# Projections in halves of 256 columns and some weighed values head by head: 1,280 TensorE instructions in every two slots

**Profile.** How to read it: one execution, slowest core, us unless ns; L and a number is a source line. 1 busy time by engine, 2 the same in 40 slices (tenths; PEclk the granted TensorE clock), 3 DMA queues, 4 the chain that set the end, 5 groups by cost and what they waited for, 6 DMA issues and landing times.

```text
span 534.7 us, 19049 instructions; the slowest of 8 cores (527.5 to 534.7 us)
## 1 busy us (share of the span) xinstructions
PE 488.9 (91%) x7480; PEld 408.3 (76%) x7480; DVE 417.7 (78%) x720; ACT 425.1 (80%) x918; POOL 308.1 (58%) x288
## 2 busy tenths in 40 slices
PE   4667999999999999999989989998999798989996
PEld 1446888988888898889888878887898687845555
DVE  3877899998999999999989998998799544443442
ACT  2464799887888889888888888986888576699994
POOL 6575687674886668865778656887354000006630
PEclk9968999999999999999999999998999999999998
DMA  7747322543235442345423454234532200000000
GB/s 200 180 98 180 95 69 75 131 129 95 66 90 150 139 99 72 97 120 140 112 75 90 118 134 112 71 89 117 140 95 58 66 2 2 0 2 1 0 2 11
DMA packets 28280, 47.09 MB, mean 88 GB/s; under 512 B 5152, under 2 KB 7072, under 8 KB 28192
## 3 DMA queue, kind: packets, MB, share of 16 engines
q1 hardware_dynamic: 28192, 45.87, 32.3%
HBM read 20.29 MB, written 0.13 MB: 38 GB/s over the span
## 4 chain that ended last, share of the span: by engine, by line
PE 71%; DVE 12%; issue 9%; ACT 8%; DMA 1%; DVEq 0%; SPq 0%; ACTq 0%
PE ps_s L412 7%; PE ps_f L430 7%; PE ps_f L453 5%; PE ps_gg L420 4%; DVE products L1063 4%; PE ps_s L390 4%; PE ps_gg L328 4%; PE ps_gg L330 3%; PE ps_gg L329 3%; PE ps_gg L400 3%; PE ps_o L367 3%; PE ps_gg L367 3%; PE ps_f L466 3%; PE ps_o L328 2%; PE ps_s L538 2%
## 5 line engine op out<-in xcount | busy, mean ns | idle before, releaser
L1369 POOL TENSOR_TENSOR qk<-qk,rnorm 128x512 f32<-128x512 f32 x96 | 98.3, 1043 | 105.0 <-ACT rnorm L755 104.9
L1363 POOL TENSOR_TENSOR qk<-products 128x512 f32<-128x512 f32 x96 | 122.0, 1281 | 12.3 <-DVE products L1063 12.2
L1063 DVE TENSOR_TENSOR products<-ps_gg,table 128x1024 f32<-128x1024 f32 x71 | 84.4, 1214 | 0.0
L704 ACT ACT_TABLE_LOAD x53 | 68.0, 1283 | 1.7 <-PEq L1481 0.7
L1382 POOL TENSOR_TENSOR v_block<-v_block 128x514 f32<-128x514 f32 x21 | 24.3, 1156 | 75.1 <-ACT v_block L879 73.9
L1069 DVE TENSOR_REDUCE norm<-square 128x8 f32<-128x512 f32 x96 | 65.1, 679 | 1.2 <-ACT square L746 0.4
L1343 POOL TENSOR_TENSOR w_split<-raw,w_split 128x512 fp32r<-128x512 f32 x36 | 46.1, 1283 | 13.7 <-ACT w_split L728 13.7
L412 PE MATMUL ps_s<-v_block,pT 128*32 128x128 f32 x1536 | 47.1, 274 | 0.0
L412 PEld LDWEIGHTS ps_s<-v_block,pT 128*32 128x32 f32 x1536 | 40.4, 110 | 8.4 <-issue 8.0
L430 PE MATMUL ps_f<-oT,tail 128*128 128x128 f32 x384 | 46.8, 275 | 0.0
L746 ACT ACTIVATE square<-ps_gg 128x512 f32<-128x512 f32 x71 | 42.2, 595 | 4.6 <-PE ps_gg L330 4.6
(11 more groups left out here) (245 smaller groups left out, 1218.0 us busy)
## 6 DMA issues: line engine op xcount, KB each, us to landing
v_block<-v SPq DMA_DIRECT2D x144, 128.0 KB, 2.4
raw<-in_wqkv SPq DMA_DIRECT2D x42, 256.0 KB, 4.3
tail<-in_tail SPq DMA_DIRECT2D x24, 272.0 KB, 3.9
v_block<-v SPq DMA_DIRECT2D x84, 64.0 KB, 2.0
v_block<-v_block SPq DMA_DIRECT2D x2, 512.0 KB, 12.3
qks<-in_qks SPq DMA_DIRECT2D x6, 128.0 KB, 4.3
tail<-in_last SPq DMA_DIRECT2D x4, 176.0 KB, 3.3
rope<-in_rope SPq DMA_DIRECT2D x1, 512.0 KB, 8.4
```

What stands on the lines that cost most here:

```text
L704: nc.scalar.preload_act_table_set(name)
L1063: nc.vector.tensor_tensor(products[:, c, :, :].rearrange("p k (h e) -> p k h e", e=E), heads(bank_of(s, c)).unsqueeze(1).to_broadcast([P, ...
L1363: nc.gpsimd.tensor_tensor(split(qk[:, c, :]), split(products[:, c, 0, :]), split(products[:, c, 1, :])[:, :, ::-1, :], ALU.add).then_inc(a ...
L1369: nc.gpsimd.tensor_tensor(part, part, rnorm[:, s % 2, c, :].unsqueeze(2).to_broadcast([P, 8, E]), ALU.mult).then_inc(scaled[c], 1)
```

**Timings so far.**

| | before |
|---|---|
| time, median of 3 runs (lowest to highest) | 538.75 us (538.04 to 539.78) |
| the profiled execution | 536.43 us, span 534.7 us |
| spans of the eight cores | 527.5 to 534.7 us |
| TensorE matmuls | 488.9 us busy (91%), 7480 |
| TensorE weight loads | 408.3 us busy (76%), 7480 |
| VectorE | 417.7 us (78%) |
| ScalarE | 425.1 us (80%) |
| GpSimd | 308.1 us (58%) |
| instruction queues: packets, MB | q8: 61, 1.00; q14: 27, 0.22 |
| the chain that ended last | TensorE 71%, VectorE 12%, issue 9%, ScalarE 8% |

**Task.**

```python
def attn_layer(x, Wqkv, qs, ksc, Wo):
    qkv = x @ Wqkv                           # 128 channels to 3 * 1024
    q, k, v = jnp.split(qkv, 3, -1)          # 16 heads of 64
    ...
    q = l2norm(q) * qs
    k = l2norm(k) * ksc
    ...                                      # rotary tables on q and k
    sim = jnp.einsum('bhwie,bhwje->bhwij', bq, bk2) * QK_SCALE   # windows of 32, each with the one before
    sim = jnp.where(mask, -jnp.finfo(sim.dtype).max, sim)
    attn = jax.nn.softmax(sim, -1)
    out = jnp.einsum('bhwij,bhwje->bhwie', attn, bv2)
    ...
    return out @ Wo
for i in range(DEPTH):                       # DEPTH = 6
    x = attn_layer(shift_tokens(x), Wqkv[i], q_scale[i], k_scale[i], Wo[i]) + x
    x = ffn_layer(shift_tokens(x), ln_g[i], ln_b[i], W1[i], b1[i], W2[i], b2[i]) + x
```

**Change tried.** In every slot from the third on, some chunks of the projection are written in two halves of 256 columns: the two value chunks in even slots, the four query and key chunks in odd slots. A chunk in halves takes six matmuls in place of three. In odd slots the values of the first three pairs of heads are weighed with one matmul for each head and window, of 64 columns, in place of one for each pair and window. This adds 18 projection matmuls and 24 weighing matmuls (12 products in two parts each) in two slots, each with its weight load: 84 instructions. By the count in the change's title a pair of slots then has 1,280 instructions, its waits among them. What is computed, and the semaphores, stay as they were.

```diff
+IN_HALVES = 3
...
                     g, part = claim((PROJECTS if s else FIRST)[c], read, s + 1), slice(c * CHUNK, (c + 1) * CHUNK)
-                    nc.tensor.matmul(g, xs_high[:, s % 2, :], weights(s, 0)[:, part], start=True, stop=False)
-                    nc.tensor.matmul(g, xs_high[:, s % 2, :], weights(s, 1)[:, part], start=False, stop=False)
-                    nc.tensor.matmul(g, xs_low[:, s % 2, :], weights(s, 0)[:, part], start=False, stop=True).then_inc(projected[c], 1)
+                    n = CHUNK // 2 if s > 1 and (s % 2 == 0) == (c >= 4) else CHUNK
+                    for lo in range(0, CHUNK, n):
+                        own, dst = slice(part.start + lo, part.start + lo + n), g[:, lo:lo + n]
+                        nc.tensor.matmul(dst, xs_high[:, s % 2, :], weights(s, 0)[:, own], start=True, stop=False, skip_group_check=n < CHUNK)
+                        nc.tensor.matmul(dst, xs_high[:, s % 2, :], weights(s, 1)[:, own], start=False, stop=False, skip_group_check=n < CHUNK)
+                        last = nc.tensor.matmul(dst, xs_low[:, s % 2, :], weights(s, 0)[:, own], start=False, stop=True, skip_group_check=n < CHUNK)
+                    last.then_inc(projected[c], 1)
...
                     values = v_block[:, s % 2].rearrange("p w (z j e) -> p w j z e", z=2, e=E)
                     for pair in range(4 * g, 4 * g + 4):
-                        for w in range(WINDOWS):
-                            last = nc.tensor.matmul(heads(ps_s[W * w:W * w + W, P * pair:P * pair + P]), pT[:, pair, W * w:W * w + W], values[:, w, pair, :, :],
-                                                    start=True, stop=True, tile_position=(0, W * w), skip_group_check=True)
+                        n = 1 if s % 2 and pair < IN_HALVES else 2
+                        for z in range(0, 2, n):
+                            for w in range(WINDOWS):
+                                last = nc.tensor.matmul(heads(ps_s[W * w:W * w + W, P * pair + E * z:P * pair + E * (z + n)]), pT[:, pair, W * w:W * w + W], values[:, w, pair, z:z + n, :],
+                                                        start=True, stop=True, tile_position=(0, W * w), skip_group_check=True)
                     last.then_inc(weighed[g], 1)
```

**Estimate beforehand.** The prediction took TensorE, busy 91% of the span, to bound the 24 slots. From 538.75 us it took off 9 us of late packets and added a price of 4.5 us: about 534 us, range 527 to 545 us.

**Effect.** The kernel now needs 1.6% less time.

The changed kernel takes 529.69 us (median of nine runs), the kernel before 537.47 us over the ten runs that it has by now. The ratio is 0.9844, with a 95% interval from 0.9814 to 0.9874: 1.56% less, 8.4 us of 537.5. Two executions of the changed kernel, of 587.8 and 547.5 us, had one die at a lower granted clock and are left out of the ratio, as is one of 557.9 us of the kernel before beside the experiments.

A forecast was written before the change was run, and what follows sets the result against it.

The forecast's parts named there:

- The gain: TensorE's 12.0 us of issue waits before score products and projections are late instruction packets; about 9 us comes back.
- Where the ends would lie: With 1,280 instructions per two slots, packet boundaries return to two places, near the middle and near the start of the scores.
- The price: Added projection matmuls cost about 0.02 us each, 3.5 us over eleven pairs; with 1 us for weighing, 4.5 us.
- The weighing: Twice as many matmuls of 64 columns take hardly longer: below 0.1 us per two slots, 1 us in all.
- The way to the other side: Boundary fixed at a bad place breaks one score block in each of twelve pairs, 18 us; about 549 us; slower 0.29.

**Why the direction was right and the size was not.**

**The main cause.** TensorE's instructions come in packets of 256, and the score products, 128 matmuls with their loads in about 1.5 us, use them up faster than the next packet comes. In the kernel before, every third slot had a packet end about 200 instructions into the 256 of its score products, and there TensorE mostly stood until the next packet had come. In the traces of the eight cores 39 such blocks of score products were broken by a stop of over 0.5 us, 8.4 us per core. In the changed kernel, 1,280 instructions in two slots are five packets, the ends stay at 124 and 38 instructions into the score products, and no score block breaks. Measured: 537.5 us x (1 - 0.9844) = 8.4 us less. That it is the place of the ends and not the new pieces, two runs show. With the same work from slot 2 on and the ends in every second slot moved to 242 instructions into the score products by 138 instructions more in the first two slots, the kernel took 548.5 us beside 535.7 us of the kernel before on the same chip: 88 of 88 blocks broke where the ends lay, 21.0 us per core. With the projections in halves but 1,232 instructions in two slots, so that the ends wander again, it took 538.5 us, more than the 535.7 us of the kernel before.

**The gain, forecast at 9 us of 12.** The forecast read the 12.0 us in which TensorE waited for nothing that the profile shows as late instruction packets. Right, by its size and by where it came from: the waits before the score products, 6.6 to 8.5 us by core in the list of waits, went to none, and from matmul to matmul they were worth 8.4 us. The other 3.8 us of the 12, before projections, stayed at 3.7 us. The longest wait among them was a late packet too, but at a place right behind the first slot's scores that the change does not move.

**Where the ends would lie.** The forecast had the packet ends near the middle and near the start of the 256 instructions of the scores. Right: the count of the programs gives 124 and 38.

**The price, forecast at 4.5 us.** This is the step that failed. Of the 0.23 us between projection matmuls of 512 columns, 0.21 us was taken to be columns and 0.02 us a cost of each matmul that every added one would pay: 3.5 us in all. (By its own figures that is eleven times 18 x 0.02 us, 4.0 us.) But matmuls of 256 columns start 0.12 us apart, hardly more than half of 0.23 us, so nearly all of the two hundredths belongs to the columns as well. Between the scores of the second slot and those of the last, all projections take 100.9 us on one core before and after (100.7 and 100.9 us in the mean of the eight, idle time left out), with 384 matmuls and with 582. The weighing, forecast at 1 us, takes 41.5 and 41.6 us. The price is 0.1 to 0.3 us in place of 4.5 us, and 8.4 us of gain stand almost alone: hence 529.7 us and not 534 us, inside the range of 527 to 545 us, but with a change nearly twice as large as the 4.75 us forecast. Of the distance to 534 us another 1.3 us is the starting point: 538.75 us from three runs, 537.5 us from ten.

**The way to the other side, one broken block in each pair of slots and 549 us.** It did not come about here, but it is real: with the ends moved by 138 more instructions ahead, the kernel took 548.5 us. In it, eleven blocks in a core lost 1.9 us each on average, where the forecast had twelve at 1.5 us and a price of 4.5 us that isn't there; the near agreement of the sums is partly luck.

**What is open.** Why a packet starts when it does. From the second slot to the last but one it began from about 0 to 6 us after TensorE had passed the end of a packet, 1.0 to 1.7 us in the median of each kernel, and it brought what TensorE needs from the next end on. The same place in the scores (204 instructions in) broke in 15 of 80 blocks of one kernel and 8 of 8 in another. No run here separated what sets that delay. That the single heads are free and play no part of their own rests on 41.6 against 41.5 us in the traces and on a sum, since the kernel that did without them paid 25 us for matmuls of 128 columns and, that taken off, was still 2.4 us slower than the changed one.

**What to carry to other kernels.**

When an engine shows "issue" gaps in its densest stretch, number its instructions and look at the gaps modulo 256: if they agree, the stretch is likely outrunning its instruction packets. Here a period of whole packets with the ends kept away from the late part of the dense stretch removed them. The same period with the ends in the wrong place cost 21.5 us more, so the place has to be counted again after every edit ahead of it. In a kernel like this one an edit that changes the number of instructions can win or lose some per cent for this reason alone: 1.56% less and 2.4% more than the kernel before were measured with the same work from the third slot on. To fill up a period, take pieces that are free: here, halving projections to 256 columns was, and going on to 128 columns was not.

**What the runs showed that had not been expected.**

- TensorE went on 2.2 to 2.9 us after the start of a late packet in the kernel before (2.2 to 3.9 us over all kernels), of which the packet itself takes about 1 us. Packet for packet, what starts behind one end is what TensorE needs behind the next, so it has one packet in hand, and 256 instructions of score products last about 1.5 us.
- A projection matmul costs 0.23, 0.12 and 0.11 us with 512, 256 and 128 columns behind a weight load of 128 columns: nearly proportional down to 256, nearly level below.
- Weighing matmuls of 32-column tiles cost the same time per column with 128 and 64 columns: 64 in 1.95 us, 88 in 1.97 us for the same columns in all.
- A block that broke in slot 0, in the kernel with 90 instructions more ahead, lost 4.1 us and not 1.5 to 2 us. In the kernels before and after the same packet end falls right behind that block and costs 0.9 to 3.4 us there; it is the second end of the program, and why it costs more is open.
